# Weights of each second window's last half turned and placed in two parts, and a changed order of the last sums

## The edit

In every second window (p == 1) the seven column blocks of the second half's weights are turned in two parts: blocks 0 to 3 (`SPLIT`) into `ps_at`, then blocks 4 to 6 into `ps_m`, with a semaphore after the first part. ACT places each part on its own, with eight activations in place of four. In the last window ACT and DVE do so for two row groups each, and the last step's sums begin once the first part is placed; they wait for the second part ahead of block 4. The last window's first sums are no longer turned and multiplied on their own: they are read by two copies into the layout of the last sums, both are turned together with 64 columns of weights, and the last two windows go through one product of 128 columns and one addition, as the other pairs do. The last step of every fourth half (those loaded by single steps) is one transfer of 1.6 MB in place of two of 0.8 MB, and the semaphore of the half step is gone. The core of the diff:

```diff
--- before.py
+++ after.py
@@ -31,6 +31,9 @@
+SPLIT = 4
@@ -122,13 +126,10 @@
-            def load_part(half, i, h):
-                step, n = half % 4 * 2 + i, STEP // 2
-                at = (2 * i + h) * n
-                arrived = loaded[step // STEPS][step % STEPS] if h == 1 else first_loaded if half == 0 else half_loaded
-                sp.dma_start(hist[:, step, 2 * h:2 * h + 2].rearrange("p r t l -> p (r t l)"),
-                             rows_of(half, at, n)).then_inc(arrived, 16)
+            def load_first(h, arrived):
+                n = STEP // 2
+                sp.dma_start(hist[:, 0, 2 * h:2 * h + 2].rearrange("p r t l -> p (r t l)"), rows_of(0, h * n, n)).then_inc(arrived, 16)
@@ -137,12 +138,7 @@
                 load_step(half, 0)
-                if half % 4 == 3:
-                    load_part(half, 1, 0)
-                    load_part(half, 1, 1)
-                else:
-                    load_step(half, 1)
+                load_step(half, 1)
@@ -155,15 +151,13 @@
                     sp.sem_inc(loaded[step // STEPS][step % STEPS], 16)
-                if half % 4 == 3:
-                    sp.sem_inc(half_loaded, 16)
             sp.dma_start(firsts[:, 0:FIRST_END], first).then_inc(firsts_loaded, 16)
-            load_part(0, 0, 0)
-            load_part(0, 0, 1)
+            load_first(0, first_loaded)
+            load_first(1, loaded[0][0])
             load_step(0, 1)
@@ -188,7 +182,7 @@
             sp.dma_start(out[:, 0:B // 2 - P], tgt_t[:, 0:B // 2 - P]).then_inc(out_stored, 16)
-            sp.wait_ge(out_ready, WINDOWS // 2 + 1)
+            sp.wait_ge(out_ready, WINDOWS // 2)
             sp.dma_start(out[:, B // 2 - P:], tgt_t[:, B // 2 - P:]).then_inc(out_stored, 16)
@@ -276,13 +270,26 @@
-            def place_weights(w, u, groups=GROUPS):
+            def place_part(u, g, ps, first, end):
+                rows = slice(g * SQ, (g + 1) * SQ)
+                return nc.scalar.activation(w_all[rows, u, first:end, :, g].rearrange("p j t r -> p (j t) r"),
+                                            ps[rows, first * SQ:end * SQ].rearrange("p (n r) -> p n r", r=8), ACT.Relu)
+            def place_split(w, k, groups):
+                act.wait_ge(at_first_done, k + 1)
+                for g in range(groups):
+                    last = place_part(1, g, ps_at, 0, SPLIT)
+                last.then_inc(first_placed, 1)
+                act.wait_ge(at_done, 2 * w + 2)
+                for g in range(groups):
+                    last = place_part(1, g, ps_m, SPLIT, JS + 1)
+                last.then_inc(w_placed, 1)
+            def place_weights(w, u):
                 act.wait_ge(at_done, 2 * w + u + 1)
-                for g in range(groups):
-                    rows = slice(g * SQ, (g + 1) * SQ)
-                    last = nc.scalar.activation(w_all[rows, u, :, :, g].rearrange("p j t r -> p (j t) r"),
-                                                ps_at[rows, 0:(JS + 1) * SQ].rearrange("p (n r) -> p n r", r=8), ACT.Relu)
+                for g in range(GROUPS):
+                    last = place_part(u, g, ps_at, 0, JS + 1)
                 last.then_inc(w_placed, 1)
@@ -292,7 +299,14 @@
                 act.wait_ge(ctx_done, 2 * WINDOWS + 1 + i)
-                nc.scalar.copy(last_sums(i), ps_c[1 - i][:, 0:(PAIRS + 1) * SQ].rearrange("p (k c) -> p k c", c=SQ)).then_inc(last_sums_read, 1)
+                nc.scalar.copy(last_sums[:, i, :, 1], ps_c[1 - i][:, 0:(PAIRS + 1) * SQ].rearrange("p (k c) -> p k c", c=SQ)).then_inc(last_sums_read, 1)
+            def read_last_first_sums():
+                act.wait_ge(ctx_done, 2 * WINDOWS)
+                act.wait_ge(picked_done, WINDOWS)
+                nc.scalar.copy(last_sums[:, :, 0:PAIRS, 0], ps_c[0][:, 0:CU].rearrange("p (i k c) -> p i k c", i=2, c=SQ)).then_inc(last_sums_read, 1)
+                nc.scalar.copy(last_sums[:, :, PAIRS, 0], ps_c[0][:, CU:SU].rearrange("p (i c) -> p i c", c=SQ)).then_inc(last_sums_read, 1)
@@ -317,10 +331,16 @@
                     read_scores(w, 1)
-                read_sums(w, 0)
+                if last:
+                    read_last_first_sums()
+                else:
+                    read_sums(w, 0)
                 read_csum(w - 1, 1 - p)
-                place_weights(w, 1, GROUPS // 2 if last else GROUPS)
+                if p == 1:
+                    place_split(w, k, GROUPS // 2 if last else GROUPS)
+                else:
+                    place_weights(w, 1)
@@ -345,12 +365,12 @@
             act.wait_ge(w_placed, 1)
-            window(0, 0)
+            window(0, 0, 0)
             with act.Fori(0, WINDOWS // 2 - 1) as k:
-                window(k * 2 + 1, 1)
-                window(k * 2 + 2, 0)
+                window(k * 2 + 1, 1, k)
+                window(k * 2 + 2, 0, k + 1)
             last = WINDOWS - 1
-            window(last, 1)
+            window(last, 1, last // 2)
             for i in range(2):
@@ -376,18 +396,21 @@
+                def place_part(ps, first, end, placed):
+                    for g in range(GROUPS // 2, GROUPS):
+                        rows = slice(g * SQ, (g + 1) * SQ)
+                        last = nc.vector.tensor_scalar(w_all[rows, 1, first:end, :, g].rearrange("p j t r -> p (j t) r"),
+                                                       ps[rows, first * SQ:end * SQ].rearrange("p (n r) -> p n r", r=8), 0.0, None, ALU.max)
+                    last.then_inc(placed, 1)
+                dve.wait_ge(at_first_done, WINDOWS // 2)
+                place_part(ps_at, 0, SPLIT, last_first_placed)
                 dve.wait_ge(at_done, 2 * WINDOWS)
-                for g in range(GROUPS // 2, GROUPS):
-                    rows = slice(g * SQ, (g + 1) * SQ)
-                    last = nc.vector.tensor_scalar(w_all[rows, 1, :, :, g].rearrange("p j t r -> p (j t) r"),
-                                                   ps_at[rows, 0:(JS + 1) * SQ].rearrange("p (n r) -> p n r", r=8), 0.0, None, ALU.max)
-                last.then_inc(last_placed, 1)
+                place_part(ps_m, SPLIT, JS + 1, last_placed)
                 dve.wait_ge(loaded[p][s], (k + 1) * 16)
-                if p == 1 and s == STEPS - 1:
-                    dve.wait_ge(half_loaded, (k + 1) * 16)
@@ -396,10 +419,9 @@
                 k, p, s = WINDOWS // 2 - 1, 1, STEPS - 1
-                dve.wait_ge(half_loaded, (k + 1) * 16)
+                dve.wait_ge(loaded[p][s], (k + 1) * 16)
                 dve.wait_ge(ctx_done, 2 * (WINDOWS - 1) + 1)
                 turn_pairs(p, s, 0, 2)
-                dve.wait_ge(loaded[p][s], (k + 1) * 16)
                 turn_rest(p, s)
@@ -410,12 +432,6 @@
-            def add_last_target(w, ps):
-                dve.wait_ge(product_done, w - WINDOWS // 2 + 3)
-                at = slice(w * HALF, (w + 1) * HALF)
-                nc.vector.tensor_tensor(tgt_t[:, at], ps[:, 0:HALF], tgt_t[:, at], ALU.add).then_inc(out_ready, 1)
@@ -447,8 +463,7 @@
             window(WINDOWS // 2 - 1, 1)
-            add_last_target(WINDOWS - 2, ps_out)
-            add_last_target(WINDOWS - 1, ps_m)
+            add_target(WINDOWS // 2 - 1)
@@ -456,15 +471,9 @@
                     pe.wait_ge(g_placed, k * 2 + p + 1)
-                if p == 1 and s == STEPS - 1:
-                    pe.wait_ge(half_loaded, (k + 1) * 16)
-                else:
-                    pe.wait_ge(loaded[p][s], (k + 1) * 16)
+                pe.wait_ge(loaded[p][s], (k + 1) * 16)
                 for r in range(PAIRS):
-                    if p == 1 and s == STEPS - 1 and r == PAIRS // 2:
-                        pe.wait_ge(loaded[p][s], (k + 1) * 16)
                     for t in range(TILES):
@@ -498,6 +507,9 @@
                 for j in range(JS):
+                    if j == SPLIT:
+                        pe.wait_ge(w_placed, 2 * WINDOWS + 1)
+                        pe.wait_ge(last_placed, 1)
                     for t in range(TILES):
@@ -507,14 +519,17 @@
-            def turn_weights(w, u):
+            def turn_weights(w, u, split=False):
                 for j in range(JS + 1):
+                    if split and j == SPLIT:
+                        op.then_inc(at_first_done, 1)
+                    ps = ps_m if split and j >= SPLIT else ps_at
                     for g in range(GROUPS):
-                        op = nc.tensor.matmul(ps_at[g * SQ:(g + 1) * SQ, j * SQ:(j + 1) * SQ],
+                        op = nc.tensor.matmul(ps[g * SQ:(g + 1) * SQ, j * SQ:(j + 1) * SQ],
                                               att[:, L:L + SQ] if j == JS else att[:, j * SQ:(j + 1) * SQ], by_half[:, :, g // 2, :],
@@ -526,15 +541,14 @@
-            def turn_sums(u, i):
-                ps = ps_turn[u * SQ:(u + 1) * SQ, 0:P].rearrange("c (m r) -> c m r", r=8)
+            def turn_sums(i):
+                ps = ps_turn[0:2 * SQ, 0:P].rearrange("c (m r) -> c m r", r=8)
                 for k in range(PAIRS):
                     r = i * PAIRS + k
```

(46 more changed lines are left out.)

## The program it belongs to

```python
Q = target_item @ W_q                                   # (2048, 128)
K = einsum('bld,da->bla', history_sequence, W_k)
V = einsum('bld,da->bla', history_sequence, W_v)
scores = einsum('ba,bla->bl', Q, K) / sqrt(128) * mask  # mask is 0 or 1
attention = relu(scores)
out = einsum('bl,bla->ba', attention, V) @ W_o + target_item
```

## Baseline

| what | value |
| --- | --- |
| time, median of 3 (lowest to highest) | 269.68 us (269.52 to 269.69) |
| profiled execution: time, span of its records | 269.58 us, 267.5 us |
| mean granted clock of TensorE | 0.987 |
| busy: PE, DVE, ACT, POOL | 230.7, 233.7, 90.0, 83.6 us |
| history queue (q1), share of 16 DMA engines | 94.9% |
| PE scores, L469 | 103.2 us busy, 10.1 us idle before them |
| PE sums, L477 | 97.7 us busy, 3.1 us idle before them |
| DVE transposes, L364 | 213.9 us busy, no idle before them |
| ACT placement of weights, L284 | 126 activations, 44.0 us |

### One profiled run, no edit

The page is one execution under the profiler, slowest core; times in us unless marked ns, Lnnn a source line. Parts: engine busy times, 40 slices in busy tenths (PEclk is TensorE's granted clock), DMA queues, the critical chain, the costliest instruction groups (busy, mean ns, idle before and its releaser), DMA issues.

```text
span 267.5 us, 13029 instructions
## 1 busy us (share of the span) xinstructions
PE 230.7 (86%) x5880; PEld 160.1 (60%) x5880; DVE 233.7 (87%) x149; ACT 90.0 (34%) x266; POOL 83.6 (31%) x163
## 2 busy tenths in 40 slices
PE   1799797789969899888998889889998999889995
PEld 1356474556646566666765666556655666666675
DVE  4969597989859999999999999999999998999990
ACT  2512431334340343433324243432324243434311
POOL 9010142061610616152331516152341515161500
PEclk9999799999997999999999999999999999999999
DMA  7999999999999999999999999999999999999910
GB/s 244 432 427 424 423 415 424 424 429 417 436 433 427 440 433 429 436 433 429 429 429 433 429 433 429 429 410 427 425 425 428 427 415 429 424 427 423 420 79 12
DMA packets 8938, 107.91 MB, mean 403 GB/s; under 512 B 992, under 2 KB 1248, under 8 KB 3168
## 3 DMA queue, kind: packets, MB, share of 16 engines
q1 hardware_dynamic: 8784, 107.31, 94.9%
q10 hardware_dynamic: 144, 0.46, 0.4%
HBM read 107.24 MB, written 0.52 MB: 403 GB/s over the span
## 4 chain that ended last, share of the span: by engine, by line
issue 45%; POOL 23%; PE 15%; DMA 8%; ACT 5%; POOLq 1%; ACTq 1%; DVE 0%
POOL att L220 6%; DMA hist<-history 6%; POOL sums L227 6%; PE ps_at L517 4%; POOL sums L231 4%; PE ps_score L469 4%; PE ps_c L477 3%; ACT w_all L284 3%; POOL sums L233 2%; ACT msk_f L277 2%; DMA firsts<-first 2%; POOL att L218 2%; POOL sums L235 2%; POOL msk_rest L210 1%; PE ps_c L502 1%
## 5 line engine op out<-in xcount | busy, mean ns | idle before, releaser
L364 DVE STREAM_TRANSPOSE turned<-hist 128x3072 f32<-128x3072 f32 (+2 forms) x67 | 213.9, 3195 | 0.0
L469 PE MATMUL ps_score<-hist,g_cols 128*32 128x200 f32 x2048 | 103.2, 342 | 10.1 <-SPq L157 5.8
L477 PE MATMUL ps_c<-turned,w_all 128*32 128x256 f32 x1536 | 97.7, 385 | 3.1 <-ACT w_all L284 1.6
L469 PEld LDWEIGHTS ps_score<-hist,g_cols 128*32 128x32 f32 x2048 | 69.0, 112 | 31.4 <-issue 7.1
L477 PEld LDWEIGHTS ps_c<-turned,w_all 128*32 128x32 f32 x1536 | 50.3, 112 | 36.3 <-ACT w_all L284 8.2
L284 ACT ACTIVATE w_all<-ps_at 32x224 f32<-32x224 f32 x126 | 44.0, 349 | 32.5 <-PE ps_at L517 31.4
L291 ACT COPY raw<-ps_score 128x200 f32<-128x200 f32 x31 | 10.1, 327 | 118.3 <-PE ps_score L469 118.3
L218 POOL TENSOR_TENSOR att<-raw,msk_rest 128x32 f32<-128x32 f32 x31 | 7.8, 253 | 115.8 <-ACT raw L291 115.8
L361 DVE STREAM_TRANSPOSE turned_rest<-hist 128x128 f32<-128x128 f32 x64 | 18.6, 291 | 20.6 <-SPq L157 9.5
L517 PE MATMUL ps_at<-firsts,att 128*32 128x32 f32 x1792 | 22.6, 199 | 15.0 <-POOL att L220 13.9
L517 PEld LDWEIGHTS ps_at<-firsts,att 128*32 128x32 f32 x1792 | 18.9, 110 | 21.8 <-POOL att L220 20.6
(11 more groups left out here) (60 smaller groups left out, 72.9 us busy)
## 6 DMA issues: line engine op xcount, KB each, us to landing
hist<-history SPq DMA_DIRECT2D x30, 1600.0 KB, 15.5
hist<-history SPq DMA_DIRECT2D x14, 3200.0 KB, 15.1
hist<-history SPq DMA_DIRECT2D x12, 800.0 KB, 16.5
msk<-mask SPq DMA_DIRECT2D x1, 1500.0 KB, 12.0
firsts<-target_t ACTq DMA_DIRECT2D x1, 448.0 KB, 4.8
out<-firsts SPq DMA_DIRECT2D x1, 448.0 KB, 5.1
firsts<-first SPq DMA_DIRECT2D x1, 277.0 KB, 4.6
msk<-mask SPq DMA_DIRECT2D x1, 100.0 KB, 10.6
```

The lines of the kernel that those rows point to most:

```text
L364: return nc.vector.transpose(turned[:, s, first * TILES:end * TILES].rearrange("p n j c -> p n (j c)"), hist[:, p * STEPS + s, first:end]. ...
L469: op = nc.tensor.matmul(ps_score[u][t * COLS:(t + 1) * COLS, 0:L], g_cols[:, p, t, s * PAIRS + r, :], hist[:, p * STEPS + s, r, t], start= ...
L477: nc.tensor.matmul(ps_c[u][t * COLS:(t + 1) * COLS, 0:CU], w_all[:, u, j, t].rearrange("p g r -> p (g r)"), turned[:, 2 * u:2 * u + 2, bas ...
```

## Expected

The history stream was taken to hold the kernel over most of the span, and the tail to decide. 0.95 - 0.2 - 0.3 = 0.45 us off 269.68 gave 269.25 us, range 268.8 to 269.75.

## On the chip

Run time stayed within half a per cent, up by 0.15%.

| what | before | after |
| --- | --- | --- |
| time, median of 22 runs each | 269.69 us | 270.06 us |
| lowest to highest | 269.13 to 269.92 us | 269.62 to 270.39 us |
| ratio after to before | | 1.0015, 95% interval 1.0009 to 1.0021 |
| span of the profiled execution | 267.5 us | 268.0 us |

The kernel became slower by 0.4 us, a small but measured difference. The forecast was 269.25 us.

What follows compares the result with a forecast made beforehand.

Steps and rivals of the forecast that it cites:

- The placement in the loop has a stage of matmuls beside it, so eight shorter activations cost nothing that sets the end: In the loop: eight shorter activations in place of four run beside a stage of matmuls and add nothing to the time.
- The history stream holds the kernel, so a release some tenths later does no harm: Over most of the span: DMA stands at nine tenths, so a buffer released tenths of a microsecond later costs nothing.
- The last step can begin 0.95 us earlier: In the tail: the last step begins once DVE has placed the first weights, at 259.35 in place of 260.30.
- The last transpose: In the tail: it takes 0.98 us and ends near 260.8, just before the last step's second half wants it.
- The wide turn and product give 0.2 us back: In the tail: twice the weight columns in the sums' turn and a product twice as wide add an estimated 0.2 us.
- One piece of 1.6 MB costs 0.3 us: At the last step's load: scores and transposes wait for the whole piece, landing near 255.9 to 256.0, which costs 0.3 us.
- The rival named with it: At the last load: the transfer lands near 256.9, all behind shifts by 1.2 us, time 269.95; no chance of its own given.

## Afterwards

### Why the prediction was wrong

The main cause of the slowdown is the two-part placement of the weights in the seven loop windows, which the prediction had called free. With it undone there alone, and PE's matmuls left as they were, the kernel took 269.63 us beside 270.11 us for the full change on the same chip and 269.81 us for the kernel before (ratios to it 0.9995, interval 0.9987 to 1.0004, and 1.0012, interval 1.0003 to 1.0020). The first two differ by 0.48 us, or by 0.2 to 0.7 us when the twelve times of each are resampled. The traces agree: ahead of the last window PE was 0.69 and 0.78 us late in two traces of the full change and 0.12 us with whole placement in the loop. That is the cause of the slowdown and not the whole of the miss: without it the kernel stood 0.18 us under the one before, within the noise, where 0.43 us had been forecast, as two terms of the tail were mis-sized too.

**"The placement in the loop has a stage of matmuls beside it, so eight shorter activations cost nothing that sets the end": this step failed.** There was a stage of matmuls beside it, but it left only 0.20 us: ACT had placed the weights at 231.49 and PE wanted them at 231.69. An activation of 224 columns takes 349 ns, one of 128 takes 268 and one of 96 takes 242:

```profile
L275 ACT ACTIVATE w_all<-ps_at 32x224 f32<-32x224 f32 x76 | 26.5, 349 | 19.3 <-PE ps_at L532 18.6
L275 ACT ACTIVATE w_all<-ps_at 32x128 f32<-32x128 f32 x24 | 6.4, 268 | 4.3 <-PE ps_at L532 4.1
L275 ACT ACTIVATE w_all<-ps_m 32x96 f32<-32x96 f32 x24 | 5.8, 242 | 0.4
```

(the changed kernel, 62 to 250 us, by shape; busy us, mean ns, idle before). Two parts cost 268 + 242 - 349 = 161 ns more than the whole, for each of four row groups: 0.64 us; with the gaps between them the placement went from 1.44 to 2.13 us. It starts 0.2 us sooner after the half's masked scores, so it ends 0.5 us later against PE's scores, and 0.35 to 0.38 us of that reach PE. The Trainium skill bears on this: "VectorE: DVE Perf Modes", in its section on the TRN2 errata, gives ScalarE 172 cycles plus one per element from PSUM, at 1.2 GHz. An estimate from it is 330, 250 and 223 ns for the three widths; the trace agrees in shape (18 to 19 ns more at each), and has 161 ns for what one more activation costs where the page's 172 cycles make an estimated 143.

**"The history stream holds the kernel, so a release some tenths later does no harm": true for most of the span, false where it mattered.** Between halves 17 and 20 (a half is 64 targets, counted from 0) the kernel before read the scores some 7.6 us apart (153.75, 161.42, 168.97, 176.57). PE waited for data there, 1.9 us in four waits between 150 and 190 us (the profile puts them down to SyncE, which passes the arrivals on), and the delays of earlier windows were taken up: half 17 stands 0.05 us from before. From half 22 on PE ran at its own pace of 7.29 us a half (7.42 where its loop starts over, at halves 24 and 28) and no matmul waited for data. There two placements, in windows 11 and 13, cost 0.37 and 0.38 us that the stream did not take up again. DMA at nine tenths everywhere says that the transfers keep going; it does not say which engine sets the pace of the last windows. The trace before had it: scores were read at 206.17, 213.46, 220.75 and 228.04, each 7.29 us apart, under the 7.6 us of the data.

**"The last step can begin 0.95 us earlier": the mechanism was right, the size was not.** From the end of the last masking, 2.40 us passed to the last step before (257.90 to 260.30) and 1.76 us after (258.46 to 260.22), so 0.64 us were won. Two things were undersized. The first part of the weights, four sevenths of the columns, took 0.60 us of DVE and not four sevenths of 0.80 us, or 0.46: two instructions of 224 columns took 0.80 us before, and the narrower ones are not shorter in proportion:

```profile
L402 DVE TENSOR_SCALAR w_all<-ps_at 32x128 f32<-32x128 f32 x2 | 0.6, 292 | 0.0
L402 DVE TENSOR_SCALAR w_all<-ps_m 32x96 f32<-32x96 f32 x2 | 0.5, 258 | 0.0
```

And from the end of DVE's placement to PE's first matmul 0.25 us pass, which were hidden before, when PE was busy with the first turn of the sums. Most of the win is the moved turn and product: with the sums turned together alone, the last step began 259.83 - 257.85 = 1.98 us after the masking, 0.42 us sooner. The split itself is worth 0.22 us. The last transpose, which was to end near 260.8, ended at 261.54; the second half of the last step began 1.46 us behind the first (261.68) where it was 1.39 before, so this cost 0.07 us at most.

**"The wide turn and product give 0.2 us back": the term was mis-sized.** Turned together alone, with all else as before, the sums gave back 0.33 us between the last step's start and the product, and 0.12 us in product and addition: 0.45 us, nearly all of the 0.47 us that the earlier start had won (269.59 us beside 269.35 for the kernel before, ratio 1.0006, interval 0.9997 to 1.0016). The turn of eight passes takes 0.59 us for 0.43. And in the changed kernel it begins 0.21 us after the last sums are read (263.61 to 263.82), where it began after 0.06 (263.61 to 263.67), as PE is still at the first half's turn, which is wider too.

**"One piece of 1.6 MB costs 0.3 us": not in the changed kernel, where PE came 0.68 us late and the data was there.** With the two parts put back the kernel took 270.25 us beside 269.35 for the kernel before (ratio 1.0030, interval 1.0019 to 1.0041), no faster. Where PE was in time again, with whole placement in the loop, DVE waited 0.26 us for the one piece and ended the last masking 0.31 us later than before, so the size was about right there and covered in the changed kernel. The way that led to it was less sound: issues at 236.36 to 237.27 and 18.4 us to land make 254.8 to 255.7, not 255.9 to 256.0. The rival named with it, a last transfer landing near 256.9 that makes everything 1.2 us later, did not come: in the one trace where the piece was waited for, the wait ended at 255.89. That its time of 269.95 lies near the measured 270.06 is chance; with the 0.2 us given back, which it leaves out, it would have been near 270.1.

The sum, by the two traces: end of the last masking +0.56 us, from there to the last step -0.64, the two steps of sums +0.10, the turn of the sums +0.33, product and addition +0.11. That makes 0.46 us, as between the ends of the additions (265.49 and 265.95), beside the 0.37 us of the medians. The forecast had 0.3 for the first term (nothing for the loop, 0.3 for the one piece), -0.95 for the second and 0.2 for the rest, which measured 0.54: it missed by 0.26, 0.31 and 0.34 us. The loop's placement and the one piece overlap at the masking (0.56 us with both, 0.31 with the piece alone), so in these traces undoing either gives back less than its own delay.

What is not settled: the halves before the 14th differ between two traces of the changed kernel by up to 1.5 us in their start (half 4 is read 0.4 us late in one and 1.3 us in the other); from half 14 on they agree within 0.12 us, and nothing here is concluded from it.

### What to carry to other kernels

Before splitting an instruction for an earlier start, find its slack where it recurs in the loop, not only where the split is meant to help: here 0.2 us of slack against 0.7 us of added ACT time, paid twice. A DMA share of nine tenths is no proof that another engine's lateness is absorbed; compare a regular event of each half (here the reading of the scores) and see at which pace and behind which waits it runs near the end, since what PE lost here after its last wait for data was not taken up by the stream. And time freed ahead of a critical stage is worth only what the stages behind it don't take back by growing wider.

### What the runs showed of the hardware

Two windows of PE's loop were written out behind it in two different kernels. In them PE stopped for 1.43 and 1.22 us, with no semaphore or DMA to wait for that the profile shows: not where the loop was left (230.06 us in the first), but half-way through the first score step of the second written-out window, some 15 us later. Those kernels took 271.48 and 272.13 us, beside 269.35 for the kernel before. From 228 to 260 us the queue that the profile calls instruction moved five packets in each of them and none in the kernel before. The Trainium skill, "Runtime: NRT & Kernel Launch", section "Instruction fetch mechanics", says that instructions are fetched ahead sequentially and that a branch out of the fetched window costs a stall. In neither trace does PE stop at the end of the loop, so the rule on branches does not account for it; whether PE waited for one of the packets was not tested.

One activation may read its columns over the edge of two neighbouring PSUM banks: with 128 columns in one and 96 in the next it took as long as within one bank (1.43 us for four, in both).

From the end of DVE's write to PE's first dependent matmul 0.25 to 0.26 us passed in each of three traces (259.57 to 259.83, 259.71 to 259.96, 259.97 to 260.22).
